# Expert stage of a convolution and attention block: output products of two pairs in succession, into two PSUM banks

## The chip, the cores and the metric

The kernel runs on one Trainium2 chip. Each of 8 cores works on one image of the batch, and the cores exchange nothing. The metric is the device time of the slowest core in microseconds, over several executions.

## The reference

An image has 56 x 56 positions of 64 channels, here 3136 tokens. The reference first adds a convolution-like layer (all pairs of normed positions, squared relu of their products, times a projection), then an attention block of the Conformer kind, and last a mixture of 16 experts. Only the last one is touched:

```
logits = x @ gate_w + gate_b                       # 16 experts
top_probs = top two of softmax(logits), scaled to sum 1; dispatch has 0 elsewhere
h1, h2 = x @ w1[e], x @ w2[e]                       # 64 -> 128, for each e
hidden = silu(h1) * h2
expert_out = hidden @ w3[e]                         # 128 -> 64
t = t + sum over e of expert_out * dispatch[e]
```

All 16 experts are computed for all tokens; the gate is zero where an expert was not chosen.

## The kernel before, in words

The program consists of blocks. The last one holds, after the end of attention, the expert stage. It works on 7 chunks of 448 tokens (QC, NQC), numbered i = 0 to 6, and in each on 16 experts e, joined in 8 pairs q (experts 2q and 2q + 1). Each engine has its own order, written out by hand as loops, and the engines meet only through semaphores. There is no planner.

- **Expert** (`pe_experts`, L1222, matmuls at L1234). Six f16 matmuls: three products of high and low halves, each for h1 (rows 0 to 63) and h2 (rows 64 to 127). h1 and h2 go to two PSUM banks. There are HID_SLOTS = 3 such slots, banks 0 to 5, taken in turn. An expert waits until the hidden product of the expert three before it was made.
- **Silu** (`act_experts`, L1286). ScalarE writes silu(h1) into SL. **Product** (`dve_experts`, L1323). DVE multiplies by h2 into HB. SL and HB have NH = 4 buffers each, and each product waits for the pair that read the buffer last.
- **Pair** (`pe_pair`, L1141). Two float32 matmuls of w3 with HB, one for each half of the output partitions, into bank 6. Each is carried out as two passes, so a pair shows four instructions. `pair_at` puts pair q after expert 2q + 3, and the last pair of a chunk after expert 1 of the next. The pair waits until DVE has read the pair before it out of bank 6.
- **Scale** (`dve_scale`, L1312). DVE multiplies bank 6 by the gates, spread over the partitions, into OF for q = 0 and otherwise into one of two buffers TM. **Sum** (`pool_sums`, L1336). GpSimd adds TM to OF.
- **Fold** (`pe_finish`, L1201). Adds the two halves of OF by matmuls with a table and brings tokens to partitions, into bank 7; `dve_finish` (L1317) adds it to OUT. The fold of chunk i - 1 comes after expert 3 of chunk i and its pair. It waits for the last sum. The scale of pair 0 waits for the fold, since there is one OF.
- **Turn** (`pe_turn`, L1167; copied by `act_turn`, L1175). After expert 13 (TURN_AT) PE turns the gates of the next chunk into bank 7, expert by row. ScalarE copies them out. SP stores them to HBM and reads each row back, broadcast over 64 partitions, into 14 slots (`spread_gates`, L1616 and L1623). For chunk 0 the gates are spread by a matmul instead (`pe_spread`), also in bank 7, as are the transposes of `pe_tokens`.
- **Store** (L1631). SP stores a chunk's result after its fold was added.

Semaphores count with credits: SP adds to some at the start, so a wait for a count of n may mean fewer events (3 credits for hid_ready, 2 for eo_ready, scaled_ready and sum_done).

Of the kernel before, what the change touches and what calls it, by code (L numbers as in the profile page):

```python
# [27 lines left out]
QC = 448  # L28
NQC = T // QC
# [11 lines left out]
EXPERTS, HID = 16, 128  # L41
# [35 lines left out]
def build(nc, x, tables, trig, iota, sel, params, dw, w_conv, w_f1u, w_f1d, w_f2u, w_f2d,  # L77
          wqk, wv, wo, w_pw1, w_pw2, w_gate, b_gate, w_e1, w_e2, w_e3, out):
    with ExitStack() as ctx:
# [3 lines left out]
        def sem(name):  # L83
# [21 lines left out]
        e3 = sb("e3", [128, EXPERTS, C])  # L105
# [30 lines left out]
        prf = PR[:, :, :, :].rearrange("p a h n -> p (a h n)")  # L136
# [1 line left out]
        NSM = 6  # L138
        SM = prf[:, 5 * 2 * CH:(5 + NSM) * 2 * CH].rearrange("p (a n) -> p a n", a=NSM)
        FA = prf[:, 0:2 * FB * CH].rearrange("p (a f n) -> p a f n", a=2, f=FB)  # L140
        NH = 4
        SL = prf[:, 0:NH * QC].rearrange("p (a n) -> p a n", a=NH)
        HB = prf[:, NH * QC:2 * NH * QC].rearrange("p (a n) -> p a n", a=NH)
        DB, TM, OF = [prf[:, k * QC:(k + 2) * QC].rearrange("p (a n) -> p a n", a=2) for k in (2 * NH, 2 * NH + 2)] \
            + [prf[:, (2 * NH + 4) * QC:(2 * NH + 5) * QC]]
        CI, CX = [prf[:, k * (HALF + 2 * PAD):(k + 1) * (HALF + 2 * PAD)] for k in range(2)]
        SWAPS = [slice(CH * c + 2 * PAD if c else 0, CH * (c + 1) + 2 * PAD) for c in range(NCH)]
        SWAP_PARTS = [c + 1 for c in range(NCH)]
# [21 lines left out]
        ps = ctx.enter_context(nc.psum_tensor("ps", [128, 8, 512], F32))  # L170
# [945 lines left out]
        with nc.Block() as block:  # L1116
            NB = (NHT + 3) // 4
            TC = QC // TOK
            PAIRS = EXPERTS // 2
# [5 lines left out]
            def hidden_slot(i, e):  # L1125
                return (i * EXPERTS + e) % HID_SLOTS

            def pair_at(i, e, first):

                if e % 2 == 0 or (first and e == 1):  # L1130
                    return None
                return (i - 1, PAIRS - 1) if e == 1 else (i, (e - 3) // 2)

            def pe_pair(pe, i, q):
                pe.wait_ge(hid_ready, i * EXPERTS + (HID_SLOTS + 2 * q + 2))
                if (i, q) == (0, 0):

                    pe.wait_ge(route_step[1], 1)
                pe.wait_ge(scaled_ready, i * PAIRS + (q + 2))
                for k in range(2):  # L1140
                    mm = pe.matmul(ps[64 * k:64 * k + 64, 6, 0:QC], e3[:, 2 * q + k, :], HB[:, (2 * q + k) % NH, :], start=True, stop=True)  # L1141
                mm.then_inc(eo_ready, 1)

            def spread_at(i, e, first):
# [43 lines left out]
            def pe_finish(pe, i, last=False):  # L1188

                pe.wait_ge(sum_done, i * (PAIRS - 1) + (PAIRS - 1 + 2 - last))  # L1190
                if i == 0:
                    pe.wait_ge(spread_copied, PAIRS + 1)
                elif not last:
                    pe.wait_ge(dp_copied, i + 2)
                pe.wait_ge(fin_added, i + 1)
                if last:
                    pe.wait_ge(scaled_ready, i * PAIRS + PAIRS + 2)
                for t in range(TC):
                    terms = [OF] + [TM[:, (PAIRS - 1) % 2, :]] * last
                    for k, term in enumerate(terms):  # L1200
                        mm = pe.matmul(ps[0:TOK, 7, C * t:C * (t + 1)], term[:, TOK * t:TOK * (t + 1)], tb("fold")[:, 0:C],  # L1201
                                       start=(k == 0), stop=(k == len(terms) - 1))
                mm.then_inc(fin_ready, 1)
# [18 lines left out]
            def pe_experts(pe, i, first):  # L1222
                for e in range(EXPERTS):

                    pe.wait_ge(hid_ready, i * EXPERTS + e + 1)
                    s = hidden_slot(i, e)
                    if first and e == 2:

                        pe.wait_ge(lo_ready, 4 * NCH - 2)
                    terms = ((e_hi, 0), (e_hi, 1), (e_lo, 0))  # L1230
                    for n, (w, part) in enumerate(terms):
                        for k in range(2):
                            rows = slice(C * k, C * (k + 1))
                            mm = pe.matmul(ps[:, 2 * s + k, 0:QC], w[rows, e, :], XHL[rows, part, ds(i * QC, QC)],  # L1234
                                           start=(n == 0), stop=(n == len(terms) - 1))
                    mm.then_inc(h_ready, 1)
                    if e == 2 and first:


                        pe.wait_ge(lo_ready, 4 * NCH)  # L1240
                        pe_gates(pe, 1)
                        pe.wait_ge(route_step[0], 14)
                        pe_turn(pe, 0)
                    if spread_at(i, e, first):
                        pe_spread(pe, *spread_at(i, e, first))
                    if pair_at(i, e, first):
                        pe_pair(pe, *pair_at(i, e, first))
                    if e == 3 and not first:
                        pe_finish(pe, i - 1)
                    if first and e in TOKENS_AFTER:  # L1250
                        pe_tokens(pe, TOKENS_AFTER.index(e))
                    if e == TURN_AT and i + 1 < NQC:
                        if first:
                            pe.wait_ge(route_step[1], 12)
                            pe.wait_ge(spread_copied, (e - 1) // 2 + 1)
                        else:
                            pe.wait_ge(fin_added, i + 1)
                        pe_turn(pe, i + 1)

            def act_spread(act, i, q):  # L1260
# [21 lines left out]
            def act_experts(act, i, first):  # L1282
                for e in range(EXPERTS):
                    act.wait_ge(h_ready, i * EXPERTS + (e + 1))
                    act.wait_ge(hid_ready, i * EXPERTS + (e + 1))
                    act.activation(SL[:, e % NH, :], ps[:, 2 * hidden_slot(i, e), 0:QC], ACT.Silu).then_inc(gsilu_ready, 1)  # L1286
                    if first and e == 2:
                        act_turn(act, 0)
                    pair = spread_at(i, e, first)
                    if pair:  # L1290
                        act_spread(act, *pair)
                    if first and e in TOKENS_AFTER:
                        act_tokens(act, TOKENS_AFTER.index(e))
                    if e == TANH_AFTER and first:
                        act_tanh(act, 1)
                    if e == TURN_AT and i + 1 < NQC:
                        act_turn(act, i + 1)

            def dve_scale(dve, i, q):
                dve.wait_ge(eo_ready, i * PAIRS + (EO_SLOTS + q + 1))  # L1300
                if i:
                    slot, turn = broadcast_of(i, q)
                    dve.wait_ge(gate_landed[slot], 32 * (turn + 1))
                    gates = GB[:, slot, :]
                else:
                    dve.wait_ge(spread_copied, q + 2)
                    gates = DB[:, q % 2, :]
                if q == 0:
                    dve.wait_ge(fin_ready, i + 1)
                else:  # L1310
                    dve.wait_ge(sum_done, i * (PAIRS - 1) + max(q, 2))
                dve.tensor_tensor(TM[:, q % 2, :] if q else OF, gates, ps[:, 6, 0:QC], ALU.mult).then_inc(scaled_ready, 1)  # L1312

            def dve_finish(dve, i):
                dve.wait_ge(fin_ready, i + 2)
# [3 lines left out]
            def dve_experts(dve, i, first, route=None):  # L1319
                for e in range(EXPERTS):  # L1320
                    dve.wait_ge(gsilu_ready, i * EXPERTS + (e + 1))
                    dve.wait_ge(eo_ready, i * PAIRS + (e // 2 + 1))
                    dve.tensor_tensor(HB[:, e % NH, :], SL[:, e % NH, :], ps[:, 2 * hidden_slot(i, e) + 1, 0:QC], ALU.mult).then_inc(hid_ready, 1)  # L1323
                    if first and e in REST_AFTER:
                        route(1, REST_AFTER[e])
                    if e == 3 and not first:
                        dve_finish(dve, i - 1)
                    pair = pair_at(i, e, first)
                    if pair:
                        dve_scale(dve, *pair)  # L1330

            def pool_sums(pool, i):
                for q in range(1, PAIRS - (i == NQC - 1)):
                    pool.wait_ge(sum_done, i * (PAIRS - 1) + (q + 1))
                    pool.wait_ge(scaled_ready, i * PAIRS + (q + 3))
                    pool.tensor_tensor(OF, OF, TM[:, q % 2, :], ALU.add).then_inc(sum_done, 1)  # L1336

            @block.tensor
            def _(pe):
# [67 lines left out]
                pe_experts(pe, 0, True)  # L1407
                for i in range(1, NQC):
                    pe_experts(pe, i, False)
                pe_pair(pe, NQC - 1, PAIRS - 1)  # L1410
                pe_finish(pe, NQC - 1, last=True)

# [38 lines left out]
            def _(dve):  # L1451
# [141 lines left out]
                dve_experts(dve, 0, True, route)  # L1593
                for i in range(1, NQC):
                    dve_experts(dve, i, False)
                dve_scale(dve, NQC - 1, PAIRS - 1)
                dve_finish(dve, NQC - 1)

# [156 lines left out]
```

## Time and profile before

| what | value |
| --- | --- |
| median of 3 runs | 956.3 us (954.47 to 957.17) |
| profiled execution, own time | 954.11 us |
| its span, slowest core (core 3) | 952.3 us (cores: 947.0 to 952.3) |
| busy PE, DVE, ACT, POOL | 872.4, 697.0, 630.3, 148.0 us |
| expert stage, about | from 803 us to the end |
| one middle chunk of it | 18.69 us |

The span is the time from the first to the last instruction on the slowest core; the device time has a little more around it. PE is TensorE, PEld its weight loads, DVE VectorE, ACT ScalarE, POOL GpSimd, SP the engine that issues the DMAs. A matmul's end in the profile is modelled, so the distance from start to start says more than the busy time.

### The profile page before, as it was taken

The numbers are of one execution on the slowest core, as the hardware profiler recorded it, in microseconds if no ns is written. First come the engines' busy times: TensorE is split into PE (matmuls) and PEld (weight loads), VectorE is DVE, ScalarE is ACT, GpSimd is POOL, SyncE is SP. The second block draws the span as 40 slices with busy tenths as digits, with TensorE's granted clock in tenths as the row PEclk, the third lists the DMA queues.
The fourth block names the chain that finished last, engine by engine and source line by source line (L and its number), as shares of the span: only waits on it lengthen the run. The fifth ranks groups of instructions, "written<-read, shape, count | busy, mean of one in ns | idle before, by whom it ended". The sixth has DMA issues, their size and how long they took to land. (4 is left out here: it accounts for less than half of the span.)

```text
span 952.3 us, 19456 instructions; the slowest of 8 cores (947.0 to 952.3 us)
## 1 busy us (share of the span) xinstructions
PE 872.4 (92%) x7944; PEld 326.4 (34%) x7944; DVE 697.0 (73%) x995; ACT 630.3 (66%) x1218; POOL 148.0 (16%) x136
## 2 busy tenths in 40 slices
PE   4999999888898998999999999999998998899997
PEld 3443443334333332222222222223244444333333
DVE  3678776567799998998998989940058748877775
ACT  3655655874346677788888888889965277544543
POOL 0599100018000000000000000000020001234443
PEclk9999999999799999999999999999999999999998
DMA  8000000005200000000000000000000000055434
GB/s 212 2 1 1 2 1 1 0 1 140 64 1 2 2 2 1 1 2 1 2 2 1 1 2 1 2 2 1 2 1 1 1 1 1 7 107 122 97 96 82
DMA packets 19160, 23.09 MB, mean 24 GB/s; under 512 B 9920, under 2 KB 16992, under 8 KB 18912
## 3 DMA queue, kind: packets, MB, share of 16 engines
q1 hardware_dynamic: 18272, 19.60, 9.3%
q0 software_dynamic: 512, 1.61, 0.6%
q8 instruction: 62, 1.02, 0.4%
q10 hardware_dynamic: 288, 0.66, 0.2%
q14 instruction: 26, 0.21, 0.1%
HBM read 16.06 MB, written 0.97 MB: 18 GB/s over the span
## 5 line engine op out<-in xcount | busy, mean ns | idle before, releaser
L1065 ACT ACTIVATE PR<-ps 128x512 f32<-128x512 f32 (+2 forms) x700 | 333.4, 630 | 93.8 <-PE ps L1027 90.8
L747 DVE TENSOR_REDUCE pmx<-ps 128x2 f32<-128x896 f32 x343 | 356.3, 1086 | 44.7 <-PE ps L735 41.8
L1027 PE MATMUL ps<-QB,KB 98*32 98x512 f16 (+2 forms) x2800 | 202.6, 360 | 13.9 <-ACT QB L780 7.2
L997 PE MATMUL ps<-PR,V 128*32 128x512 f32 (+2 forms) x1400 | 166.3, 549 | 1.1 <-ACT PR L1065 1.1
L458 DVE TENSOR_TENSOR PR<-PR 128x784 f32<-128x784 f32 x100 | 97.9, 1032 | 33.7 <-ACT PR L538 33.7
L1027 PEld LDWEIGHTS ps<-QB,KB 98*32 98x32 f16 x2800 | 62.3, 95 | 158.0 <-ACT PR L1065 102.2
L538 ACT ACTIVATE PR<-ps 128x784 f32<-128x784 f32 x100 | 75.9, 825 | 53.8 <-PE ps L413 53.3
L735 PE MATMUL ps<-G,hall 64*128 64x448 f16 x560 | 92.3, 360 | 11.9 <-DVE pmx L747 11.7
L1286 ACT ACTIVATE PR<-ps 128x448 f32<-128x448 f32 x112 | 60.8, 545 | 54.6 <-PE ps L1234 52.4
L1323 DVE TENSOR_TENSOR PR<-PR,ps 128x448 f32<-128x448 f32 x112 | 66.8, 620 | 24.3 <-ACT PR L1286 24.3
L1602 POOL TENSOR_SCALAR X<-X,par 128x392 f32<-128x392 f32 x4 | 5.1, 1286 | 452.6 <-POOLq L970 452.6
L432 PE MATMUL ps<-PR,V 128*64 128x392 f32 x400 | 73.5, 501 | 1.9 <-DVE PR L458 1.9
L1336 POOL TENSOR_TENSOR PR<-PR 128x448 f32<-128x448 f32 x48 | 54.6, 1138 | 89.1 <-DVE PR L1312 89.1
L735 PEld LDWEIGHTS ps<-G,hall 64*128 64x128 f16 x560 | 24.8, 93 | 115.1 <-DVE pmx L747 57.6
L1234 PE MATMUL ps<-XHL,e_hi 64*128 64x448 f16 x448 | 62.7, 352 | 0.4 <-DVE V L1463 0.4
L413 PE MATMUL ps<-XHL 64*128 64x392 f16 x600 | 57.6, 327 | 1.0 <-PEq L250 0.9
L1141 PE MATMUL ps<-PR,e 128*64 128x448 f32 x224 | 54.5, 564 | 4.3 <-DVE PR L1312 4.3
L1079 DVE COPY XHL<-ps 128x512 f32<-128x512 f32 (+2 forms) x7 | 4.3, 621 | 58.7 <-PE ps L997 58.7
L997 PEld LDWEIGHTS ps<-PR,V 128*32 128x32 f32 x1400 | 35.4, 110 | 28.5 <-ACT PR L1065 12.9
L1234 PE MATMUL ps<-XHL,e_lo 64*128 64x448 f16 x224 | 40.8, 349 | 0.0
L578 PE MATMUL ps<-QB,tab 128*128 128x392 f32 x80 | 35.1, 520 | 4.6 <-DVE QB L614 2.7
L413 PEld LDWEIGHTS ps<-XHL 64*128 64x128 f16 x600 | 26.1, 94 | 36.4 <-issue 20.6
(226 smaller groups left out, 846.7 us busy)
## 6 DMA issues: line engine op xcount, KB each, us to landing
KB<-gate_rows SPq DMA_DIRECT2D x96, 112.0 KB, 4.4
KB<-in_w_e SPq DMA_DIRECT2D x2, 512.0 KB, 7.9
QB<-Z SPq DMA_DIRECT2D x8, 112.0 KB, 2.5
KB<-G SPq DMA_DIRECT2D x8, 112.0 KB, 3.2
xt<-in_x SPq DMA_DIRECT2D x2, 392.0 KB, 6.4
out<-V SPq DMA_DIRECT2D x7, 112.0 KB, 5.1
QB<-Z SPq DMA_DIRECT2D x8, 84.0 KB, 3.3
KB<-G SPq DMA_DIRECT2D x8, 84.0 KB, 2.5
```

Of the source, the lines that this page charges most:

```text
L413: mm = pe.matmul(ps[:, 2 * s + h, 0:CH], XHL[rows, key_part, key0(j):key0(j) + 128], XHL[rows, part, ds(i * CH + HALF * h, CH)], start=(t ...
L432: mm = pe.matmul(ps[64 * h:64 * h + 64, 6 + i % 2, 0:CH], T0[:, k, :], SM[:, n % NSM, CH * h:CH * (h + 1)], start=(k == 0), stop=(k == KT ...
L458: dve.tensor_tensor(SM[:, n % NSM, :], r, r, ALU.mult).then_inc(simsq_ready, 1)
L538: act.activation(RL[:, n % RELU_SLOTS, :].rearrange("p (h n) -> p h n", h=2), ps[:, 2 * s:2 * s + 2, 0:CH], ACT.Relu).then_inc(relu_ready, 1)
L735: mm = pe.matmul(ps[:, bank + e, 0:QC], q, k, start=True, stop=True)
L747: dve.tensor_reduce(pmx[:, 2 * n:2 * n + 2, kc:kc + 1], ps[:, 3 + 2 * (g % 2):5 + 2 * (g % 2), 0:QC], AX.X, ALU.max).then_inc(max_read[g % ...
L997: mm = pe.matmul(ps[32 * h:32 * h + 32, 7, 0:w], V[:, k, 32 * h:32 * h + 32], PR[:, k % PV_SLOTS, h, 0:w], start=(k == 0), stop=(k == KT - 1))
L1027: mm = pe.matmul(ps[KEY_TILE * q:KEY_TILE * (q + 1), score_bank(i, n), 0:AWIDTHS[i]], KB[0:MROW + 2, h, keys], QB[0:MROW + 2, h, chunk(i)] ...
L1065: act.activation(PR[:, j % PV_SLOTS, h, 0:AWIDTHS[i]], ps[:, score_bank(i, n), 0:AWIDTHS[i]], ACT.Exp).then_inc(exp_ready, 1)
L1234: mm = pe.matmul(ps[:, 2 * s + k, 0:QC], w[rows, e, :], XHL[rows, part, ds(i * QC, QC)], start=(n == 0), stop=(n == len(terms) - 1))
L1286: act.activation(SL[:, e % NH, :], ps[:, 2 * hidden_slot(i, e), 0:QC], ACT.Silu).then_inc(gsilu_ready, 1)
L1323: dve.tensor_tensor(HB[:, e % NH, :], SL[:, e % NH, :], ps[:, 2 * hidden_slot(i, e) + 1, 0:QC], ALU.mult).then_inc(hid_ready, 1)
```

## The change

The change has four parts, all in the expert stage.

1. NH goes from 4 to 8, and OF becomes two buffers, taken by chunk in turn. The waits that guarded the single buffers are loosened to match.
2. From chunk 1 on, pairs come two in succession, after experts 1, 5, 9 and 13 (`pairs_at`). Even pairs write bank 6 and odd ones bank 7. After expert 1 come the last two pairs of the chunk before (in chunk 1 only pair 7 of chunk 0). Chunk 0 keeps its order and its one bank.
3. The fold of the chunk before moves from after expert 3 to after expert 7 (FINISH_AT), on PE and on DVE.
4. The turn for the next chunk moves, from chunk 1 on, from after expert 13 to after expert 11 (TURN_LATER_AT), on PE and on ScalarE.

Since bank 7 is now shared by pairs, fold and turn, each waits for the last reader of what was there.

```diff
-        NH = 4
+        NH = 8
...
+            def pairs_at(i, e, first):
+
+                if i == 0:
+                    return [(0, (e - 3) // 2)] if e % 2 and e > 1 else []
+                if e % 4 != 1:
+                    return []
+                if e == 1:
+                    return [(0, PAIRS - 1)] if i == 1 else [(i - 1, PAIRS - 2), (i - 1, PAIRS - 1)]
+                return [(i, (e - 5) // 2), (i, (e - 3) // 2)]
+
+            def pair_bank(i, q):
+                return 6 + (q % 2 if i else 0)
+
+            FINISH_AT, TURN_LATER_AT = 7, EXPERTS - 5
...
-                pe.wait_ge(scaled_ready, i * PAIRS + (q + 2))
+                pe.wait_ge(scaled_ready, i * PAIRS + (q + 2 - (i > 1 or i == 1 and q > 0)))
+                if pair_bank(i, q) == 7:
+                    if (i, q) == (1, 1):
+                        pe.wait_ge(spread_copied, PAIRS + 1)
+                    elif q == 3:
+                        pe.wait_ge(fin_added, i + 1)
+                    elif q == 5 and i + 1 < NQC:
+                        pe.wait_ge(dp_copied, i + 2)
                 for k in range(2):
-                    mm = pe.matmul(ps[64 * k:64 * k + 64, 6, 0:QC], e3[:, 2 * q + k, :], HB[:, (2 * q + k) % NH, :], start=True, stop=True)
+                    mm = pe.matmul(ps[64 * k:64 * k + 64, pair_bank(i, q), 0:QC], e3[:, 2 * q + k, :], HB[:, (2 * q + k) % NH, :], start=True, stop=True)
...
             def pe_finish(pe, i, last=False):
 
                 pe.wait_ge(sum_done, i * (PAIRS - 1) + (PAIRS - 1 + 2 - last))
-                if i == 0:
-                    pe.wait_ge(spread_copied, PAIRS + 1)
-                elif not last:
-                    pe.wait_ge(dp_copied, i + 2)
                 pe.wait_ge(fin_added, i + 1)
+                if not last:
+                    pe.wait_ge(scaled_ready, (i + 1) * PAIRS + 4)
...
-                    if pair_at(i, e, first):
-                        pe_pair(pe, *pair_at(i, e, first))
-                    if e == 3 and not first:
+                    for pair in pairs_at(i, e, first):
+                        pe_pair(pe, *pair)
+                    if e == FINISH_AT and not first:
                         pe_finish(pe, i - 1)
...
-                    if e == TURN_AT and i + 1 < NQC:
+                    if e == (TURN_AT if first else TURN_LATER_AT) and i + 1 < NQC:
                         if first:
                             pe.wait_ge(route_step[1], 12)
                             pe.wait_ge(spread_copied, (e - 1) // 2 + 1)
                         else:
-                            pe.wait_ge(fin_added, i + 1)
+                            pe.wait_ge(scaled_ready, i * PAIRS + 6)
                         pe_turn(pe, i + 1)
...
                 if q == 0:
-                    dve.wait_ge(fin_ready, i + 1)
+                    dve.wait_ge(fin_ready, max(i, 1))
...
-                    dve.wait_ge(eo_ready, i * PAIRS + (e // 2 + 1))
+                    if i * PAIRS + e // 2 > NH // 2:
+                        dve.wait_ge(eo_ready, i * PAIRS + (e // 2 + 3 - NH // 2))
...
+                pe_pair(pe, NQC - 1, PAIRS - 2)
                 pe_pair(pe, NQC - 1, PAIRS - 1)
                 pe_finish(pe, NQC - 1, last=True)
```

`dve_experts` takes its scales from `pairs_at` in the same way, and DVE's end has the scale of pair 6 before that of pair 7.

## Rows read from the trace of the kernel before

**Rows 1.** The page: busy time (share) and instructions; costliest groups, with mean ns.
```profile
PE 872.4 (92%) x7944; PEld 326.4 (34%) x7944; DVE 697.0 (73%) x995; ACT 630.3 (66%) x1218; POOL 148.0 (16%) x136
...
L1323 DVE TENSOR_TENSOR PR<-PR,ps 128x448 f32<-128x448 f32 x112 | 66.8, 620 | 24.3 <-ACT PR L1286 24.3
```

**Rows 2.** Stretches by chunk: length, busy us per engine, PEclk, DMA share, GB/s.
```profile
836.84:855.53 18.69, 18.63 (x142) 6.75 (x144) 14.17 (x25) 9.25 (x17) 7.97 (x7) 1.00 0.53 101
...
892.92:911.92 19.00, 18.62 (x142) 6.74 (x144) 14.18 (x25) 9.25 (x17) 7.99 (x7) 1.00 0.55 110
911.92:930.62 18.70, 18.64 (x143) 6.76 (x144) 14.17 (x25) 9.25 (x17) 7.97 (x7) 1.00 0.46 97
```

**Rows 3.** Order of time, one pair: start us, us, engine, line, operation, count.
```profile
850.12 0.55 PE L1234 MATMUL ps<-XHL,e_hi 64*128 64x448 f16 x4
...
850.69 0.54 PE L1234 MATMUL ps<-XHL,e_hi 64*128 64x448 f16 x4
850.90 1.11 ACT L1286 ACTIVATE PR<-ps 128x448 f32<-128x448 f32 x2 [1.03 <-PE ps L1234]
...
851.35 0.97 PE L1141 MATMUL ps<-PR,e 128*64 128x448 f32 x4
851.47 1.19 DVE L1323 TENSOR_TENSOR PR<-PR,ps 128x448 f32<-128x448 f32 x2 [0.42 <-ACT PR L1286]
852.26 0.55 PE L1234 MATMUL ps<-XHL,e_hi 64*128 64x448 f16 x4
```

**Rows 4.** Order of time, convolution stage (three and two pairs); L1141's weight loads, ns.
```profile
103.20 2.20 PE L432 MATMUL ps<-PR,V 128*64 128x392 f32 x12
...
110.65 1.54 PE L432 MATMUL ps<-PR,V 128*64 128x392 f32 x8
...
L1141 PEld LDWEIGHTS ps<-PR,e x224: 132/134/137, 809.2 to 944.5; 128*64 128x64 f32 x112
```

**Rows 5.** Order of time: pair, fold, next expert; last, the late fold.
```profile
853.50 0.97 PE L1141 MATMUL ps<-PR,e 128*64 128x448 f32 x4
...
854.53 1.00 PE L1201 MATMUL ps<-tab,PR 128*112 128x64 f32 x8
855.46 0.55 PE L1234 MATMUL ps<-XHL,e_hi 64*128 64x448 f16 x4
...
910.92 1.00 PE L1201 MATMUL ps<-tab,PR 128*112 128x64 f32 x8 [0.38 <-POOL PR L1336]
```

**Rows 6.** Order of time: the turn and the expert after it.
```profile
866.18 0.55 PE L1167 MATMUL ps<-tab,V 112*16 112x112 f32 x4
...
866.66 0.55 PE L1234 MATMUL ps<-XHL,e_hi 64*128 64x448 f16 x4
```

**Rows 7.** Order of time, the end of the stage.
```profile
942.50 0.97 PE L1141 MATMUL ps<-PR,e 128*64 128x448 f32 x4
942.62 1.19 DVE L1323 TENSOR_TENSOR PR<-PR,ps 128x448 f32<-128x448 f32 x2 [0.43 <-ACT PR L1286]
943.73 0.61 DVE L1312 TENSOR_TENSOR PR<-KB,ps 128x448 f32<-128x448 f32 x1
...
944.49 1.13 POOL L1336 TENSOR_TENSOR PR<-PR 128x448 f32<-128x448 f32 x1 [1.01 <-DVE PR L1312]
944.49 0.97 PE L1141 MATMUL ps<-PR,e 128*64 128x448 f32 x4 [1.01 <-DVE PR L1312]
945.50 0.62 DVE L1312 TENSOR_TENSOR PR<-KB,ps 128x448 f32<-128x448 f32 x1 [1.16 <-PE ps L1141]
...
946.27 3.15 PE L1201 MATMUL ps<-tab,PR 128*112 128x64 f32 x16 [0.80 <-DVE PR L1312]
```

**Rows 8.** Stretches at the end, columns as in rows 2.
```profile
946.00:946.50 0.50, 0.23 (x2) 0.27 (x3) 0.12 (x1) 0.00 (x0) 0.00 (x0) 0.84 0.00 0
946.50:947.00 0.50, 0.50 (x5) 0.50 (x4) 0.00 (x0) 0.00 (x0) 0.00 (x0) 0.50 0.00 0
```

More of the change, by code:

```diff
@@ L140, in build @@
         FA = prf[:, 0:2 * FB * CH].rearrange("p (a f n) -> p a f n", a=2, f=FB)
-        NH = 4
+        NH = 8
         SL = prf[:, 0:NH * QC].rearrange("p (a n) -> p a n", a=NH)
         HB = prf[:, NH * QC:2 * NH * QC].rearrange("p (a n) -> p a n", a=NH)
-        DB, TM, OF = [prf[:, k * QC:(k + 2) * QC].rearrange("p (a n) -> p a n", a=2) for k in (2 * NH, 2 * NH + 2)] \
-            + [prf[:, (2 * NH + 4) * QC:(2 * NH + 5) * QC]]
+        DB, TM, OF = [prf[:, k * QC:(k + 2) * QC].rearrange("p (a n) -> p a n", a=2) for k in (2 * NH, 2 * NH + 2, 2 * NH + 4)]
         CI, CX = [prf[:, k * (HALF + 2 * PAD):(k + 1) * (HALF + 2 * PAD)] for k in range(2)]
@@ L1126, in hidden_slot @@
                 return (i * EXPERTS + e) % HID_SLOTS
[L1128 to L1132, printed above, removed]
+            def pairs_at(i, e, first):
[9 more added lines that the diff above has]
+            FINISH_AT, TURN_LATER_AT = 7, EXPERTS - 5
             def pe_pair(pe, i, q):
@@ L1198, in pe_finish @@
                 for t in range(TC):
-                    terms = [OF] + [TM[:, (PAIRS - 1) % 2, :]] * last
+                    terms = [OF[:, i % 2, :]] + [TM[:, (PAIRS - 1) % 2, :]] * last
                     for k, term in enumerate(terms):
@@ L1295, in act_experts @@
                         act_tanh(act, 1)
-                    if e == TURN_AT and i + 1 < NQC:
+                    if e == (TURN_AT if first else TURN_LATER_AT) and i + 1 < NQC:
                         act_turn(act, i + 1)
@@ L1308, in dve_scale @@
                 if q == 0:
-                    dve.wait_ge(fin_ready, i + 1)
+                    dve.wait_ge(fin_ready, max(i, 1))
                 else:
                     dve.wait_ge(sum_done, i * (PAIRS - 1) + max(q, 2))
-                dve.tensor_tensor(TM[:, q % 2, :] if q else OF, gates, ps[:, 6, 0:QC], ALU.mult).then_inc(scaled_ready, 1)
+                dve.tensor_tensor(TM[:, q % 2, :] if q else OF[:, i % 2, :], gates, ps[:, pair_bank(i, q), 0:QC], ALU.mult).then_inc(scaled_ready, 1)
             def dve_finish(dve, i):
@@ L1325, in dve_experts @@
                         route(1, REST_AFTER[e])
-                    if e == 3 and not first:
+                    if e == FINISH_AT and not first:
                         dve_finish(dve, i - 1)
-                    pair = pair_at(i, e, first)
-                    if pair:
+                    for pair in pairs_at(i, e, first):
                         dve_scale(dve, *pair)
@@ L1335, in pool_sums @@
                     pool.wait_ge(scaled_ready, i * PAIRS + (q + 3))
-                    pool.tensor_tensor(OF, OF, TM[:, q % 2, :], ALU.add).then_inc(sum_done, 1)
+                    pool.tensor_tensor(OF[:, i % 2, :], OF[:, i % 2, :], TM[:, q % 2, :], ALU.add).then_inc(sum_done, 1)
             @block.tensor
@@ L1595, in _ @@
                     dve_experts(dve, i, False)
+                dve_scale(dve, NQC - 1, PAIRS - 2)
                 dve_scale(dve, NQC - 1, PAIRS - 1)
```

## The prediction

> **What bounds the kernel now.** I read the page first, then the stretches of the expert stage, then its instructions in order of time. The page gives PE 92% of the span and every other engine less [rows 1]. In the expert stage one chunk of 448 tokens takes 18.69 us, of which PE is busy 18.63 and DVE 14.2; one chunk takes 19.00 [rows 2]. So a chunk is as long as the work that PE issues, at the full clock, and only what shortens PE's own stream or its waits counts.
>
> The order of time shows what this stream is made of [rows 3]. Two experts start 0.57 apart (850.12, 850.69), the pair product starts at 851.35, the next expert at 852.26: 2.14 a pair, 8 times a chunk. Six 448-column f16 matmuls of an expert take 0.573. So the second expert is over at 851.263 and the pair starts 0.087 later: a gap on the way in. What the pair itself needs is read where pairs of the same shape already stand back to back, in the convolution stage: three pairs of 392 columns take 2.20, two take 1.54, so one more costs 0.66, or 0.754 scaled to 448 columns [rows 4]. The pair at 851.35 holds PE for 0.91, so about 0.156 is a gap on the way out. Both gaps together, 0.243 us, are what a change from experts (64 rows by 128 columns) to pairs (128 by 64) and back costs here.
>
> **The change part by part.** Chunk 0 keeps its order. I follow the trace's profiled execution (span 952.3, own time 954.11).
>
> *Pairs two by two.* In chunks 1 to 6 the pairs come in twos after experts 5, 9, 13 and after expert 1 of the next chunk, four experts between them. Twos: 6 after expert 5, 6 after expert 9, 6 after expert 13, and 5 after expert 1 (chunk 1 has one pair there): 23. Each removes one way in and out, 0.243, if the second pair costs 0.754 as in rows 4. That alone would be 5.6 us.
>
> *What four experts in a row meet.* The hidden products still have three PSUM slots. Expert d may start only when DVE has multiplied expert a. From rows 3: a's ScalarE pass starts 0.78 after a (850.12 to 850.90), DVE's product 0.57 after that (851.47), and lasts 0.62 [rows 1]; from its end to PE I take 0.15, as from the end of the scale (943.73 + 0.61) to the pair at 944.49 [rows 7]. That is 2.12 after a's start. Three experts take only 1.72. So PE, which now waits for nothing here, stalls 0.40 before the fourth expert, unless something stands between. The bounds: 0.25 with no latency from DVE to PE, 0.55 with twice the 0.15. I take 0.40. This is the new wait; behind it on PE stand expert d and both pairs, and everything else waits for PE.
>
> Something does stand between in two places. The fold of the chunk before (8 instructions) now comes after expert 7, second of its four, and the turn of the gates after expert 11, likewise: both delay expert c by more than 0.40, so no stall is left in these. The stall is paid in the four after expert 1 (6 times), around the chunk's border (5 times) and in the last chunk, where no turn is left, once more: 12 times.
>
> *Each kind of group.*
> - Stalled, 12 times: +0.40 - 0.243 = +0.157, together +1.88. Its length is 4 x 0.573 + 0.40 + 0.087 + 2 x 0.754 + 0.156 = 4.44, against 2 x 2.14 before.
> - With the fold, 6 times: before, from the pair at 853.50 to the expert at 855.46 is 1.96, 1.05 more than a pair's 0.91 [rows 5]. After, the fold lies between experts: 0.087 in and 0.93 for itself and the way out (854.53 to 855.46), 1.02. So -0.03 - 0.243 = -0.27, together -1.64. PE's wait for GpSimd's last sum goes, because that sum is now some 4 us ahead of the fold.
> - With the turn, 5 times: it takes 0.48 before, after a pair [rows 6], and 0.087 more now, since it needs its own way in: +0.087 - 0.243 = -0.156, together -0.78. ScalarE's copy of it hides behind the wait for the next expert.
>
> The ways in of fold and turn occur nowhere in this trace after an expert. From below they are nothing, from above a whole 0.243; I take 0.087, the nearest row. That bounds the 11 places at -1.0 and +1.7 around my sum.
>
> *The late GpSimd sum.* The chunk of 19.00 is longer by 0.31 because the fold there waited for GpSimd [rows 2, 5]. With the fold later this is hidden: -0.31.
>
> *What DVE does meanwhile.* It runs two products, two more and two scales, in order. In a stalled group, with a at 0: product of d from 2.12 + 1.35 = 3.47 to 4.09, then the scales to 4.70 and 5.31. The next group's first product is due at 4.44 + 1.35 = 5.79, so DVE keeps 0.5 of slack. Second banks: the fold waits for the scale of the pair in bank 7 (5.31 + 0.15 = 5.46, wanted at 4.44 + 1.146 + 0.087 = 5.67), the turn likewise (about 6.08 for 6.30). Slack 0.2 each, so no cost; if DVE slipped by 0.4, it would be 0.2 on 11 places, 2 us. GpSimd adds 1.14 per pair in 4.1 or more per two pairs and stays off the path. The later fold moves the store of the chunk back by some 4 us, the earlier turn moves the stores and broadcasts of the gates on SP forward; they are wanted one expert pair later than before too, and have no part in the sum. Eight buffers relax only a wait that PE's own order already met.
>
> *The end.* After the last experts the last pair waits today for the scale of the pair before it, since both use bank 6 (944.49); with bank 7 it waits only for the product of expert 15 (942.62 + 1.19 + 0.15 = 943.96). Its scale comes at 944.98 and ends at 945.60; GpSimd's last sum ends at 944.49 + 1.13 = 945.62, unchanged. The fold starts at about 945.75 instead of 946.27: -0.52 [rows 7]. PE's clock stands at its lower level, 1.2 GHz, for nearly all of this fold: the granted clock falls in the half microsecond from 946.00, after PE had only one pair in 2.8 us [rows 8]. The 16 instructions take 3.15, where 8 at the full clock take 0.93 [rows 5, 7]. If the fall stays where it is in time, about half a microsecond more of the fold runs at twice the speed: -0.25.
>
> **The sum.** +1.88 - 1.64 - 0.78 - 0.31 - 0.52 - 0.25 = -1.6 us. The span becomes 950.7, the profiled execution's time 952.5. The runs shown have a median of 956.3, 2.2 above the profiled time; the same difference from the median gives 954.7. A measurement of this kernel can tell about 0.3% (2.9 us) from no change, so this is no change with a lean to faster.
>
> **The rivals.**
> - *Each second pair pays for its weights: 960.9, slower.* The price of rows 4 is from another stage, where the same buffer feeds long accumulations; here each pair has waits of its own ahead of it. A pair loads four weight blocks, two for each half of the columns, and the halves run side by side. If PE could not load them under the pair before, two of 0.134 in series would stand open, and each of 23 twos would cost 0.27 more: -1.6 + 6.2 = +4.6. With one open block it is +1.5, or 957.8. From 0.12 of open load a two the total is no gain any more. For it: LDWEIGHTS of the pair do need 0.134 [rows 4]. Against it: the additional pair of rows 4 took 0.66, within 0.01 of what 392 columns at two passes need. Chance 0.17, half for either size.
>   The Trainium skill (TensorE: Matmul & The Clock Gate, "Part 3: Packing small matmuls", The mechanism) says that LDWEIGHTS overlaps running matmuls only where their row groups differ. Both pairs use all rows, so by that rule this rival would be the case, 960.9 instead of 954.7; the blocks of rows 4 do not agree with it.
> - *No stall before the fourth expert: 949.9, faster.* If PE takes a finished product earlier than worked out, or the group's own rhythm spreads the experts, up to 12 x 0.40 = 4.8 goes. Against it: the chain of three durations in rows 3 alone makes 1.97. Chance 0.10, most of it for part of this gain.
> - *The clock holds through the last fold: 953.7.* With a pause between the last two pairs of 0.5 instead of 1.0, the fall may come after the fold: 3.15 - 1.86 = 1.29 instead of 0.25. Against it: all of the last stretch still has PE idle for more than half. Chance 0.13.
>
> **How the numbers follow.** The forecast, 954.7, has 0.60; its own range from the bounds of the stall (12 x 0.15 = 1.8) and of the ways in is 952.8 to 957.0. Faster by over 0.3% (under 953.4): 0.15 of the forecast's 0.60, 0.4 of 0.13 and all of 0.10, 0.24 or about 0.25. Slower by over 0.3% (over 959.2): half of the weights case, 0.09. The rest, 0.66, is no change. The range to hold 8 in 10 reaches into the faster case and over the smaller weights case: 951.8 to 958.0.
>
> **What would show it.** In the changed profile: eight instructions of the pairs in one block of 1.7 us (2.0 if weights stand open); PE idle by 0.4 ahead of every fourth expert and released by DVE's product, 12 times, and not behind fold or turn; chunks 2 to 5 at about 18.6 us each; the last fold starting 1.0 after the last pair's end or less, with its 16 instructions near 3 us. The forecast is wrong if a chunk takes under 18.2 or over 18.9, or if DVE's scales, not PE, end the waits of fold and turn.

## The result, and the profile after

The changed kernel takes 952.2 us (median of 13 runs) against 956.3 us before (13 runs). The ratio is 0.9966, with a 95% interval of 0.9957 to 0.9975: faster by 0.34%. In a few executions one die ran at a lower clock throughout and took much longer; they are left out of every ratio here. A second measurement, the last row of the table below, gave 0.9973 (0.9963 to 0.9984).

Medians of 950 us say little on parts of 0.1 us. The traces say more. The first expert starts anywhere from 798 to 805 us, depending on core and run, since the stages ahead vary. From it on, the stage has the same length on every core within a few hundredths, with exceptions in two runs that are named there. So one figure serves for all kernels here, the **stage length**: on core 3 from the first expert matmul to the start of the last fold. It is 143.29 us before (802.98 to 946.27) and 140.77 after. The last fold follows: 3.15 on core 3 before (2.79 to 3.15 over the cores, 2.90 in the mean) and 1.78 on all cores after. Together that is 3.6 us less in the mean over the cores, 3.9 on core 3, against 4.1 in the medians and 3.3 (2.4 to 4.1) by the ratio. The shorter fold reaches the end of every core's span: from the start of the last fold to there it is 5.7 to 6.0 us before and 4.6 to 4.7 after.

The changed kernel, stretches of one chunk each, from expert 2 to expert 2 (columns as in rows 2):

```profile
853.61:872.02 18.41, 18.09 (x142) 7.10 (x140) 14.18 (x26) 9.16 (x17) 7.95 (x7) 1.00 0.55 128
872.02:890.44 18.42, 18.10 (x142) 7.11 (x141) 14.19 (x26) 9.16 (x17) 7.94 (x7) 1.00 0.49 112
```

A chunk is 0.28 shorter than in [rows 2], and PE, which was busy 18.63 of 18.69, now is so for 18.09 of 18.41: 0.3 of it is waiting that was not there before, as the profile's modelled ends count it. The order of time shows where.

```profile
853.61 0.55 PE L1247 MATMUL ps<-XHL,e_hi 64*128 64x448 f16 x4
...
854.18 0.54 PE L1247 MATMUL ps<-XHL,e_hi 64*128 64x448 f16 x4
854.39 1.68 ACT L1299 ACTIVATE PR<-ps 128x448 f32<-128x448 f32 x3 [1.78 <-PE ps L1247]
...
854.75 0.54 PE L1247 MATMUL ps<-XHL,e_hi 64*128 64x448 f16 x4
854.97 1.76 DVE L1337 TENSOR_TENSOR PR<-PR,ps 128x448 f32<-128x448 f32 x3 [0.62 <-ACT PR L1299]
...
855.64 0.55 PE L1247 MATMUL ps<-XHL,e_hi 64*128 64x448 f16 x4 [0.16 <-DVE PR L1337]
...
856.32 1.72 PE L1156 MATMUL ps<-PR,e 128*64 128x448 f32 x8
857.97 0.55 PE L1247 MATMUL ps<-XHL,e_hi 64*128 64x448 f16 x4
...
859.21 1.00 PE L1214 MATMUL ps<-tab,PR 128*112 128x64 f32 x8
860.14 0.55 PE L1247 MATMUL ps<-XHL,e_hi 64*128 64x448 f16 x4
...
861.38 1.72 PE L1156 MATMUL ps<-PR,e 128*64 128x448 f32 x8
863.04 0.55 PE L1247 MATMUL ps<-XHL,e_hi 64*128 64x448 f16 x4
...
864.28 0.55 PE L1182 MATMUL ps<-tab,V 112*16 112x112 f32 x4
864.76 0.55 PE L1247 MATMUL ps<-XHL,e_hi 64*128 64x448 f16 x4
...
866.00 1.72 PE L1156 MATMUL ps<-PR,e 128*64 128x448 f32 x8
867.66 0.55 PE L1247 MATMUL ps<-XHL,e_hi 64*128 64x448 f16 x4
```

Experts 2, 3 and 4 start at 853.61, 854.18 and 854.75, 0.57 apart. Expert 5 starts at 855.64, 0.89 later: a stall of 0.32, released by DVE's first product (from 854.97). Two pairs hold PE from 856.32 to 857.97, 1.65, where one holds it for 0.91 [rows 3]: the second costs 0.74, and 0.75 in the next two groups. The four with the fold (857.97 to 863.04) takes 5.07, and the one with the turn (to 867.66) 4.62, both without a stall. The view of waits, from 836 to 945 us, counts the stalls:

```profile
PE ps L1247 <- DVE PR L1337: 1.9, 12, 0.2
```

Twelve waits of 0.16. The end of a matmul is modelled, and that of the expert before the wait lies 0.16 later than the 0.57 from start to start; measured from start to start the stall is 0.32.

The end of the stage, in order of time, and the stretches there:

```profile
942.31 0.97 PE L1156 MATMUL ps<-PR,e 128*64 128x448 f32 x4
942.43 1.19 DVE L1337 TENSOR_TENSOR PR<-PR,ps 128x448 f32<-128x448 f32 x2 [0.62 <-ACT PR L1299]
...
943.67 0.97 PE L1156 MATMUL ps<-PR,e 128*64 128x448 f32 x4 [0.39 <-DVE PR L1337]
944.29 1.13 POOL L1349 TENSOR_TENSOR PR<-PR 128x448 f32<-128x448 f32 x1 [0.54 <-DVE PR L1325]
...
945.48 1.78 PE L1214 MATMUL ps<-tab,PR 128*112 128x64 f32 x16 [0.83 <-POOL PR L1349]
...
945.00:946.00 1.00, 0.52 (x5) 0.53 (x6) 0.32 (x1) 0.00 (x0) 0.42 (x1) 1.00 0.00 0
946.00:947.00 1.00, 1.00 (x12) 1.00 (x12) 0.00 (x0) 0.00 (x0) 0.00 (x0) 1.00 0.00 0
...
948.00:949.00 1.00, 0.00 (x0) 0.00 (x0) 0.00 (x0) 0.00 (x0) 0.00 (x0) 0.78 0.34 72
```

The last pair comes 1.36 after the one before instead of 1.99, and the fold's 16 instructions take 1.78 instead of 3.15 [rows 7]. The granted clock stays at 2.4 GHz through it, where it fell to 1.2 before [rows 8]. In stretches of 0.1 us the fall comes 0.0 to 0.4 us after the start of the last fold before, and about 3 us after it (2.7 to 3.1 over the cores) in the changed kernel, when the fold is over. GpSimd's sum (944.29 + 1.13 = 945.42) now ends the wait for the fold.

### The profile page after: what moved, and what is told of

The parts are those of the page before. It is cut to its first block and busy times, and to the rows that moved or that the text cites. A ratio compares the mean times of both kernels' runs of the same rounds, so it can differ in the third digit from the quotient of the medians.

```text
span 950.2 us, 19446 instructions; the slowest of 8 cores (946.6 to 950.2 us)
## 1 busy us (share of the span) xinstructions
PE 868.5 (91%) x7944; PEld 328.7 (35%) x7944; DVE 697.4 (73%) x995; ACT 629.7 (66%) x1218; POOL 147.8 (16%) x136
## 5 line engine op out<-in xcount | busy, mean ns | idle before, releaser
L1156 PE MATMUL ps<-PR,e 128*64 128x448 f32 x224 | 49.4, 553 | 3.7 <-DVE PR L1325 3.3
```

The costliest lines, as they stand in the source:

```text
L1156: mm = pe.matmul(ps[64 * k:64 * k + 64, pair_bank(i, q), 0:QC], e3[:, 2 * q + k, :], HB[:, (2 * q + k) % NH, :], start=True, stop=True)
```

## Experiments

Eleven more runs were made, the last one of the changed kernel itself. Unless said otherwise each is an edit of the changed kernel. The table gives core 3; "chunk" is from fold to fold in the middle of the stage.

| kernel | stage length | chunk | last fold | ratio to before (95%) |
| --- | --- | --- | --- | --- |
| before | 143.29 | 18.69, one 19.00 | 3.15 | |
| changed | 140.77 | 18.41 | 1.78 | 0.9966 (0.9957 to 0.9975) |
| before, last pair in bank 7 | 142.69 | 18.69, one 19.00 | 1.78 | 0.9983 (0.9973 to 0.9993) |
| last pair back in bank 6 | 141.36 | 18.41 | 1.76 | 0.9974 (0.9963 to 0.9985) |
| single pairs | 141.47 | 18.56 | 1.78 | 0.9955 (0.9939 to 0.9971) |
| extra in the stall | 140.95 | 18.42 | 1.78 | 0.9965 (0.9951 to 0.9979) |
| pairs after 0 and 3 | 138.51 | 18.00 | 1.78 | 0.9952 (0.9938 to 0.9965) |
| twos only with fold or turn | 139.90 | 18.26 | 1.79 | 0.9958 (0.9945 to 0.9972) |
| extra elsewhere | 142.82 | 18.79 | 1.78 | 0.9983 (0.9973 to 0.9994) |
| before, eight buffers | 143.29 | 18.69, one 19.00 | 3.13 (core 6: 1.76) | none |
| before, pause filled | 143.30 | 18.69, one 19.00 | 1.76 | 1.0002 (0.9992 to 1.0012) |
| runs of three | 137.70 | 17.75 | 1.79 | 0.9953 (0.9940 to 0.9966) |
| changed, once more | 140.76 | 18.41 | 1.78 | 0.9973 (0.9963 to 0.9984) |

### Before, with the last pair in bank 7

```diff
-                pe.wait_ge(scaled_ready, i * PAIRS + (q + 2))
+                end = (i, q) == (NQC - 1, PAIRS - 1)
+                pe.wait_ge(scaled_ready, i * PAIRS + (q + 2 - end))
...
-                    mm = pe.matmul(ps[64 * k:64 * k + 64, 6, 0:QC], ...
+                    mm = pe.matmul(ps[64 * k:64 * k + 64, 6 + end, 0:QC], ...
```

> The kernel before, with one edit: the very last pair product writes bank 7 instead of bank 6 and so waits only for its own hidden product. Everything up to there keeps its order. Stage length means, on core 3, from the first expert matmul to the start of the last fold: 143.29 us before, 140.77 changed. Theory (the end is worth its own part, clock included): the last fold starts 0.5 to 0.6 earlier, stage 142.7 to 142.8, and with the pause between the last two pairs 0.6 shorter the granted clock stays at its upper level, so that the 16 fold instructions take 1.8 instead of 2.8 to 3.15; in all 1.7 us, ratio 0.998. Rival (the clock holds in the changed kernel only because of what its chunks look like before the end): the fold keeps 2.8 us or more, in all 0.6 us.

The stage is 0.60 shorter, and the fold took 1.78 or 1.79 on all eight cores. One line of the change thus gives half of its gain: 0.6 in the stage and 1.1 in the fold, 1.7 of 3.6 us. The ratio agrees, though its interval (0.7 to 2.6 us) is too wide to tell the two parts apart.

### Last pair back in bank 6

```diff
-                return 6 + (q % 2 if i else 0)
+                return 6 + (q % 2 if i and (i, q) != (NQC - 1, PAIRS - 1) else 0)
```

with the matching wait.

> The changed kernel, with the very last pair back in bank 6 behind the scale before it. Theory: stage length 140.77 + 0.6 = 141.4, and the clock falls again, with 2.8 to 3.15 us for the last fold; in all 1.7 us slower than the changed kernel, about 0.998 of before. Rival (the clock depends on the shape of the chunks): the fold keeps 1.8 us, in all 0.6 us slower.

The 0.6 came (0.59). The clock did not do what the theory said. The pauses around the last pair were as long as before (pairs at 939.87 and 941.85, the fold at 943.63 on core 3), yet the fold ran at the upper level on seven of eight cores:

```profile
943.63 1.76 PE L1214 MATMUL ps<-tab,PR 128*112 128x64 f32 x16 [0.80 <-DVE PR L1325]
```

On the eighth, core 1, it took 2.34: the granted clock fell 0.9 us after the fold's start. Its stage was also the odd one, 142.12, with a granted clock of 0.83 of full speed between 810 and 820 us. So the fold kept the upper level on every core where the pause was shorter, but the pause is not the only thing that counts.

### Single pairs

```diff
-                if e % 4 != 1:
-                    return []
...
+                if e % 2 == 0:
+                    return []
+                return [(i - 1, PAIRS - 1)] if e == 1 else [(i, (e - 3) // 2)]
```

> The changed kernel with its later fold, earlier turn, two banks and eight buffers, but the pairs one by one after every odd expert as before. Theory (it is the number of changes between experts and pairs that the twos save, and the stall that takes part of it back): no stall before any fourth expert, 0.24 more for each of 23 pairs, so 2.14 a pair; stage length 143.29 less the late sum in one chunk (0.31), the fold's small wait (0.1 in each of six) and the end (0.6): 141.8 to 142.3. Rival (two banks and more buffers bring the gain, and the grouping nothing): 140.8.

The stage is 141.47: shorter than the theory's range, and longer than the rival's figure. The rows show what the range had missed:

```profile
858.17 0.97 PE L1154 MATMUL ps<-PR,e 128*64 128x448 f32 x4
859.07 1.00 PE L1212 MATMUL ps<-tab,PR 128*112 128x64 f32 x8
860.00 0.55 PE L1245 MATMUL ps<-XHL,e_hi 64*128 64x448 f16 x4
```

From pair to fold it is 0.90, where it was 1.03 before [rows 5]. The fold had waited about 0.13 for GpSimd in every chunk, the first and the late one more: before, the last sum started at 853.34 and took 1.14, and the fold followed at 854.53, 0.05 after its end. Without the grouping the change brings 1.82 of the stage's 2.52 us; the grouping brings the other 0.70. In the medians the two kernels can't be told apart.

### Extra work in the stall, and elsewhere

Two f16 matmuls ahead of an expert, which its own first pass overwrites:

```diff
+                    if e in EXTRA and i > 0:
+                        for k in range(2):
+                            rows = slice(C * k, C * (k + 1))
+                            pe.matmul(ps[:, 2 * s + k, 0:QC], e_hi[rows, e, :], XHL[rows, 0, ds(i * QC, QC)], start=True, stop=True)
```

with EXTRA = (0, 4), then (8, 12).

> The changed kernel, with two more f16 matmuls (0.19 us of TensorE) ahead of experts 0 and 4 of every chunk from 1 on, a first pass that the expert's own first pass overwrites. Expert 4, and expert 0 from chunk 2 on, is the third of the fours before whose last expert TensorE stands still. Theory (the 0.32 there is a wait for DVE's product, and TensorE is free): 11 of the 12 extras cost nothing, stage length 140.77 + 0.19 = 141.0, and the gap before the fourth shrinks from 0.32 to 0.13. Rival (the gap is not a wait but comes with the change of instructions): all 12 cost 0.19, stage 143.0.

> The counterpart of the extra matmuls in the stall: the same 0.19 us ahead of experts 8 and 12 of chunks 1 to 6, the third ones of the fours that hold the fold or the turn and have no stall. Theory: 11 extras cost 0.19 each (the twelfth, expert 12 of chunk 6, is in a stalled four): stage 140.77 + 2.1 = 142.9. Rival (ScalarE and DVE set the pace there as well, and TensorE has room): no change, 140.8.

Ahead of experts 0 and 4 twelve extras cost 0.18 in all; ahead of 8 and 12 they cost 2.05. The first kernel, around a formerly stalled expert:

```profile
868.23 0.35 PE L1249 MATMUL ps<-XHL,e_hi 64*128 64x448 f16 x2
868.42 0.54 PE L1253 MATMUL ps<-XHL,e_hi 64*128 64x448 f16 x4
...
869.12 0.11 PEld L1253 LDWEIGHTS ps<-XHL,e_hi 64*128 64x128 f16 x4 [0.41 <-DVE PR L1343]
869.13 0.55 PE L1253 MATMUL ps<-XHL,e_hi 64*128 64x448 f16 x4
```

The fourth expert follows the third at 0.71 (868.42 to 869.13), its weight load still released by the same product. The gap is a wait with free TensorE time in it, and outside it TensorE is the bound.

### Pairs after experts 0 and 3

```diff
+                if e in (0, 3):
+                    return [(i - 1, PAIRS - 1)] if e else [(i - 1, PAIRS - 2)] if i > 1 else []
+                if e % 4 != 1 or e == 1:
+                    return []
```

> The changed kernel, with the four experts around the chunk's border and the four after them regrouped: the next to last pair of a chunk after expert 0 of the next, its last pair after expert 3, then experts 4 and 5 and two pairs as in the changed kernel. So no more than three experts follow each other without something between, at one more change between experts and pairs per chunk. Theory (three hidden slots: the stall stands before the fourth in a row only): two stalls of 0.32 less and one change of 0.24 more per chunk, 18.41 to 18.0 us; stage length 140.77 - 5 x 0.40 - 0.2 = 138.6. Rival (ScalarE's and DVE's chain has become the pace, and stalls reappear elsewhere): chunk stays at 18.3 to 18.4, stage 140 to 140.8.

138.51, where 138.6 was expected; chunks of 18.00. Both stalls are gone and nothing has taken their place.

### Twos only where fold or turn stand

```diff
+                if e in (9, 13):
+                    return [(i, (e - 5) // 2), (i, (e - 3) // 2)]
+                return {1: [(i - 1, PAIRS - 1)], 3: [(i, 0)], 5: [(i, 1)], 15: [(i, PAIRS - 2)]}.get(e, [])
```

> The changed kernel, with twos only after experts 9 and 13, where fold and turn stand among the four experts, and single pairs after experts 15, 1, 3 and 5. Theory: a stalled four (4.36) costs 0.07 more than two singles (4.29), so 11 of them saved bring 0.8: chunk 18.41 to 18.26, stage length 140.0. Rival (a two is worth having even with its stall, since DVE's scales come together): stage 140.8 or longer.

139.90 and chunks of 18.26. A two that is paid for with a stall is worth less than two single pairs, by about 0.07 (0.87 us for 11 or 12 of them).

### Eight buffers alone

```diff
-        NH = 4
+        NH = 8
```

> The kernel before, with eight buffers for silu and for the hidden product instead of four, and DVE's wait for the pair that read the buffer loosened to match; nothing else. Theory: this wait never held DVE back, stage length 143.29, ratio 1.000. Rival (the buffers gave DVE room in chunk 0, where it also makes the gates): stage shorter by up to 1 us.

On core 3 the stage is as before to the hundredth, and on no core is it shorter: two are longer by 0.04 and 0.09, and core 6 by half a microsecond (143.79), where the pair at 935.04 waits 0.43 for DVE's scale, and that scale (934.28) for the DMA of its gates. Two executions, 956.8 and 957.1 us, are too few for a ratio; the trace decides it.

The end of this run bears on the clock. Its instructions and its pauses there are those of the kernel before. On seven cores the granted clock fell 0.1 to 0.7 us after the start of the last fold, which took 2.53 to 3.13. On core 6, with pairs at 943.62 and 945.61, it did not fall until 3.4 us after:

```profile
947.38 1.76 PE L1201 MATMUL ps<-tab,PR 128*112 128x64 f32 x16 [0.80 <-DVE PR L1312]
```

### Before, with the pause filled

```diff
+                pe.wait_ge(fin_added, NQC)
+                for k in range(4):
+                    pe.matmul(ps[:, 7, 0:QC], e_hi[0:C, k, :], XHL[0:C, 0, 0:QC], start=True, stop=True)
                 pe_pair(pe, NQC - 1, PAIRS - 1)
```

> The kernel before, with four f16 matmuls of no use (0.19 us each, into bank 7, overwritten later) in TensorE's pause of 1.0 us between the last two pairs; the last pair still waits for DVE's scale, so the order and the starts stay. It asks what decides the clock of the last fold: it fell there in all eight cores before, held with the pause shortened (first experiment), and held in seven of eight cores with the pause as long but the changed chunks ahead of it. Theory (it is TensorE's idle time just before the fold, one part of several): stage length 143.3 as before, the fold at the upper level in 1.8 us instead of 2.8 to 3.15, 1.1 us less in all. Rival (the pause has no part in it, and only a moved start does it): fold 2.8 or more.

In order of time, on core 1:

```profile
944.51 0.93 PE L1412 MATMUL ps<-XHL,e_hi 64*128 64x448 f16 x4
...
945.60 0.97 PE L1141 MATMUL ps<-PR,e 128*64 128x448 f32 x4 [0.16 <-DVE PR L1312]
...
947.37 1.76 PE L1201 MATMUL ps<-tab,PR 128*112 128x64 f32 x16 [0.81 <-DVE PR L1312]
```

Counted from the stage's start, pair and fold start as in the kernel before, and the fold takes 1.76 on all eight cores. Filling TensorE's idle time ahead of the fold is thus enough to move the fall of the clock behind it (3.6 to 3.9 us after its start). That this idle time alone decides is not shown: with unfilled pauses the fold kept the upper level on core 6 of the run with eight buffers, and on seven cores with the last pair back in bank 6. The total, however, did not get shorter by the 1.1 us (0.9988) that this should be worth: 0.9992 is the lower end of the interval. The trace shows the gain in the fold and, on every core, up to the end of its span (4.6 to 4.7 us from the fold's start, 5.7 to 6.0 before); that it reaches the device time is not shown by this run.

### Runs of three

All pairs of the middle chunks in twos, with turn and fold as separators:

```diff
+                start = {0: [(0, 7)], 3: [(1, 0)]} if i == 1 else {0: [(i - 1, 5), (i - 1, 6)], 3: [(i - 1, 7), (i, 0)]}
+                rest = {6: [(i, 1)], 9: [(i, 2), (i, 3)], 11: [(i, 4)], 13: [(i, 5)]} if i == NQC - 1 \
+                    else {8: [(i, 1), (i, 2)], 13: [(i, 3), (i, 4)]}
...
+            TURN_LATER_AT = 5
+
+            def finish_at(i):
+                return 8 if i == NQC - 1 else 10
```

with the waits on bank 7 moved to match.

> The changed kernel, regrouped so that in chunks 2 to 5 no more than three experts follow each other and all pairs come in twos: after experts 0, 3, 8 and 13, with the turn after expert 5 and the fold after expert 10 as separators within the two longer stretches; the last chunk has pairs after 6, 9, 11 and 13 and the fold after 8. Theory (each change between experts and pairs costs 0.24, a stall comes only before the fourth in a row): chunk 16 x 0.573 + 4 x 1.75 + 1.03 + 0.58 = 17.8 us instead of 18.41, stage length about 137.5, in all 3.3 us less than the changed kernel, ratio to before about 0.993. Rival (with DVE busy for 80% of a chunk its two scales and products no longer fit between, and waits on DVE appear on TensorE): chunk 18.0 or more, stage 138.5 or longer.

> The changed kernel once more, on the same chip as the regrouped one, for a comparison. Both theories: stage length 140.77, ratio to before 0.9966 as measured first.

Chunks take 17.75, the stage 137.70: 3.1 us less than the changed kernel. Where the 0.2 over the expectation comes from is not shown. The last fold's wait for GpSimd, 0.8, is no candidate, since the changed kernel has it too (0.83 at 945.48). Two short waits that the changed kernel does not have stand in chunk 1, ahead of single pairs:

```profile
832.76 0.97 PE L1156 MATMUL ps<-PR,e 128*64 128x448 f32 x4 [0.16 <-DVE PR L1327]
...
835.70 0.97 PE L1156 MATMUL ps<-PR,e 128*64 128x448 f32 x4 [0.16 <-DVE PR L1339]
```

Measured on one chip the ratios are 0.9953 (0.9940 to 0.9966) and 0.9973 (0.9963 to 0.9984), and the medians of the executions that enter them 949.7 and 951.9. It is the fastest stage of all kernels run, and beats both the kernel before and the changed one in the traces; against the changed one these medians differ by 2.2 us, where the traces show 3.1, and the two intervals overlap slightly.

## Why the prediction was right in most of its mechanism and short in size

The range held the time (952.2 in 951.8 to 958.0), 0.4 from its lower end, and the direction that it leaned to was the one that came. The forecast itself, 954.7, was 2.5 too high, and the gain, put at 1.6, was 4.1 in the medians (3.3 by the ratio, 3.6 in the traces). The likeliest case, no change at 0.66, did not come; the time is just inside "faster by over 0.3%", which had 0.25 (by the second ratio, 0.9973, it would be just outside). The range reached so far down only because it left room for the faster rivals, so part of its holding is theirs.

- **Second pair at 0.754, ways in and out at 0.243: right.** 1.65 for a two, predicted as 1.664. The slower rival, weights open in each second pair, did not happen. Its rule from the Trainium skill (TensorE: Matmul & The Clock Gate, "Part 3: Packing small matmuls", The mechanism) is not what the changed trace shows: a second pair with the same rows costs 0.74 to 0.75, where 0.754 without any open weights was worked out.
- **A stall before the fourth expert, 12 times: right in place and number, too large in size.** It was put at 0.40 and is 0.32, so a middle chunk takes 18.41 and not the 18.6 that was named as a sign. Term by term: the silu starts 0.78 after the expert, the product 0.58 after that, it lasts 0.62, and from there to PE it is 0.05 (854.97 + 0.62 = 855.59 to 855.64), not the 0.15 taken from rows 7. That 0.15 was read at a scale whose record began at 943.73, while the product ahead of it ran until 943.81. The two records overlap by 0.08. If the scale took its 0.61 from the product's end on, it ended at 944.42, 0.07 ahead of the pair. 12 times 0.08 is 1.0 us, the largest part of the miss in the stage. The faster rival, no stall at all, did not happen.
- **Fold and turn hide the stall: right.** 5.07 and 4.62 for their fours, which are the predicted 0.27 and 0.15 below 5.34 and 4.77. Their ways in are about 0.1, as taken.
- **The late sum, 0.31: right.** All chunks are alike now. The wait in the first chunk's fold, about 0.1, had been left out.
- **The end, 0.52: 0.60.** The prediction had the fold follow GpSimd's last sum by 0.13 (945.62 to 945.75). It follows by 0.06 (945.42 to 945.48). That the last pair starts 0.05 after its product, and not 0.15, adds nothing, as the fold does not wait for it.
- **The clock in the last fold: this step failed.** I took the fall to stay in place in time and gained 0.25. The fall came only behind the fold, on every core, and the fold takes 1.78, 1.1 less in the mean. The rival that said so had 0.13. What argued against it, that PE is still idle for more than half there, was no ground: nothing in the trace said how much idle time the clock bears.

Summed in the stage: 12 x 0.075 - 6 x 0.27 - 5 x 0.15 - 0.31 - 0.12 - 0.60 = -2.5, the measured -2.52. With the fold it is -3.6 in the mean, inside the 2.4 to 4.1 of the ratio.

Two things were not worked out ahead. A stalled four takes 4.36, against 4.29 for two single pairs; so 12 of the 23 twos lose 0.07 each, and with the ways in of fold and turn the grouping's 5.6 us shrinks to 0.7. And the one-line part, the last pair in the other bank, carries nearly half of the whole gain in the traces.

What stays open: why the clock held with the old pauses on seven cores of the kernel with the last pair back in bank 6 and on one core of the kernel with eight buffers, so also what makes it fall in the last fold before; and whether the fold's shorter time, which reaches the end of each core's span, reaches the device time in full.

## What to carry to other kernels

Count what groups cost on both sides before forming them: each way in and out saved is worth 0.24 here, and the fourth expert in a row, with three PSUM slots, costs the whole chain of the evacuating engines (2.03) less what TensorE issues meanwhile (1.72). Work that must be done anyway, such as a fold or a turn, is worth most as a separator inside a long run. And look at the last few microseconds by themselves: a wait on one shared bank there, with the clock that fell behind it, cost 1.7 us in the traces, more than the 0.7 that all the grouping gained.

## What the runs showed of the hardware

- Two float32 pairs of matmuls, 128 rows by 64 columns, of 448 columns each, follow each other at 0.74 to 0.75 us; the change from and to 64-row f16 matmuls costs 0.10 on the way in and 0.15 on the way out. The Trainium skill (TensorEngine Tiling (Array Packing), Key Properties) states that a change of tiling mode drains TensorE. The two gaps agree with that; that they are this drain is not shown by a run.
- From the end of a DVE product (its start plus 0.62) to the start of the waiting matmul: 0.05 to 0.06 us (twelve stalls and the last pair). Records of DVE instructions that follow each other overlap: two products by 0.05 (1.19 for two of 0.62), a product and a scale by 0.08 (942.62 + 1.19 = 943.81 against 943.73).
- With pauses of 1.0 and 0.8 us around one pair ahead of the last fold, the granted clock fell from 2.4 to 1.2 GHz 0.0 to 0.4 us after the fold's start on all eight cores before. In the same stream with eight buffers it fell at 0.1 to 0.7 us on seven cores and at 3.4 on the eighth; behind the changed chunks at 2.2 us or later on seven and at 0.9 on one. With the first pause at 0.4 us, or filled with four matmuls, it fell at 2.6 us or later on all cores, when the fold was over.
